# The routing map of a mixture-of-experts stage, read and turned inside the sixth shared batch instead of after it

### What does this kernel compute?

```python
def _L0_ffn_ref(x, gate_w, gate_b, w1, b1, w3, b3, w2, b2, sw1, sb1, sw3, sb3, sw2, sb2):
    ...
    idx = jax.lax.top_k(biased, TOP_K)[1]                      # 2 of 8 experts for each token
    cw = jnp.sum(jax.nn.one_hot(idx, E, dtype=x.dtype) * weights[..., None], axis=1)
    h1 = jnp.einsum('td,efd->etf', xt, w1) + b1[:, None, :]
    h3 = jnp.einsum('td,efd->etf', xt, w3) + b3[:, None, :]
    a = swiglu(h1 * h3)
    y = jnp.einsum('etf,edf->etd', a, w2) + b2[:, None, :]
    routed = jnp.einsum('te,etd->td', cw, y)
    sh = swiglu((xt @ sw1.T + sb1) * (xt @ sw3.T + sb3))
    shared = sh @ sw2.T + sb2
    return (routed + shared).reshape(inp_shape)
```

### What was edited?

SyncE reads the map before it waits for the sixth batch's sums, behind the store of the fifth. TensorE turns the map after the sixth batch's last first-layer products (`up`) and before its second-layer products (`down`); VectorE makes the lists after the sixth batch's last activation and before its sums (`keep_y`). GpSimd waits for the stores of the early batches only before its first adding transfer, and no longer before its first gather.

```diff
@@ sync
                 for n in range(EARLY):
                     if 3 + n <= EARLY:
                         load(3 + n)
+                    if n == EARLY - 1:
+                        sp.wait_ge(mapped, 16 * 2 * TB)
+                        sp.dma_start(mraw[:].rearrange("i p c -> i (p c)"),
+                                     scratch["map"].rearrange("(i p) c -> i (p c)", p=P)).then_inc(map_in, 16)
                     store(n, scratch["x2"])
                     if n + NR < EARLY:
                         load_res(n + NR)
-                sp.wait_ge(mapped, 16 * 2 * TB)
-                sp.dma_start(mraw[:].rearrange("i p c -> i (p c)"), scratch["map"].rearrange("(i p) c -> i (p c)", p=P)
-                             ).then_inc(map_in, 16)
                 sp.wait_ge(xgturned, ROUTED)
@@ gpsimd
                 pool.wait_ge(tok_done, 2)
                 pool.wait_ge(turned, EARLY + 1)
-                for i in range(NR):
-                    pool.wait_ge(r_out[i], 16 * len(range(i, EARLY, NR)))
                 for i in range(ROUTED + ADD):
...
                     m = i - ADD
+                    if m == 0:
+                        for n in range(NR):
+                            pool.wait_ge(r_out[n], 16 * len(range(n, EARLY, NR)))
                     if m >= 0:
@@ tensor, batches(lo, hi, turned_to)
                         up(n, 2)
                         up(n, 3)
+                    if lo == 0:
+                        turn_map()
                     down(hi - 1)
+
+                def turn_map():
+                    pe.wait_ge(map_in, 16)
+                    pe.wait_ge(xT_done, (EARLY + 1) * DK)
+                    for n in range(2):
+                        last = nc.tensor.transpose(atp[:, n * P:n * P + ROUTED], mraw[:, :, n],
+                                                   k["ident"][0:ROUTED, 0:ROUTED])
+                    last.then_inc(map_turned, 1)
@@ tensor, between the early batches and groups(pe, ...)
-                pe.wait_ge(xT_done, min(EARLY + 1, B) * DK)
+                pe.wait_ge(xT_done, (EARLY + 1) * DK)
                 pe.wait_ge(hh_done, EARLY * 4)
                 pe.wait_ge(res_done, EARLY * 2)
-                pe.wait_ge(map_in, 16)
-                for n in range(2):
-                    last = nc.tensor.transpose(atp[:, n * P:n * P + ROUTED], mraw[:, :, n], k["ident"][0:ROUTED, 0:ROUTED])
-                last.then_inc(map_turned, 1)
@@ vector, batches(lo, hi)
                         act_of(n, 1)
+                    if lo == 0:
+                        read_map()
                     keep_y(hi - 1)
+
+                def read_map():
+                    dve.wait_ge(map_turned, 1)
+                    nc.vector.tensor_scalar(row[:], atp[:, 0:ROUTED], float(B * S), None, ALU.min).then_inc(tok_done, 1)
+                    nc.vector.tensor_copy(tok[:], atp[:, 0:ROUTED]).then_inc(tok_done, 1)
+                    nc.vector.tensor_copy(cwT[:], atp[:, P:P + ROUTED]).then_inc(cwT_done, 1)
@@ vector, after batches(0, EARLY)
-                dve.wait_ge(map_turned, 1)
-                nc.vector.tensor_scalar(row[:], atp[:, 0:ROUTED], float(B * S), None, ALU.min).then_inc(tok_done, 1)
-                nc.vector.tensor_copy(tok[:], atp[:, 0:ROUTED]).then_inc(tok_done, 1)
-                nc.vector.tensor_copy(cwT[:], atp[:, P:P + ROUTED]).then_inc(cwT_done, 1)
                 dve.wait_ge(cwT_done, 1)
```

### What did one profiled run look like?

One profiled execution on the slowest core, in us unless ns is written; L12 is line 12 of the kernel. 1 busy time (PEld: TensorE's weight loads), 2 busy tenths in 40 slices (PEclk: granted clock), 3 DMA queues, 4 the chain that ended last, 5 costly groups with the idle time before them and its releaser, 6 DMA issues. The chain is left out here.

```text
span 1917.2 us, 39265 instructions
## 1 busy us (share of the span) xinstructions
PE 1686.3 (88%) x10124; PEld 1020.9 (53%) x10125; DVE 1346.0 (70%) x3882; ACT 1033.4 (54%) x2065; POOL 595.3 (31%) x710
## 2 busy tenths in 40 slices
PE   5883899999979959999999999868579799999998
PEld 3552455555446635555556555457435355555554
DVE  3774777777536759898899989734354388888884
ACT  1332576667735549999999999724322122222221
POOL 0013112221235311132213221055157245555541
PEclk8995899999989979999999999979689899999999
DMA  3998555655366753433443443169413223333334
GB/s 126 263 294 202 97 102 105 111 103 99 56 202 227 233 154 71 96 72 86 99 101 66 101 101 79 33 195 314 146 48 94 63 50 55 55 55 55 57 52 121
DMA packets 357215, 222.35 MB, mean 116 GB/s; under 512 B 219205, under 2 KB 333262, under 8 KB 357070
## 3 DMA queue, kind: packets, MB, share of 16 engines
q1 hardware_dynamic: 328470, 151.73, 31.9%
q0 software_dynamic: 28672, 69.75, 15.5%
HBM read 143.35 MB, written 80.81 MB: 117 GB/s over the span
## 5 line engine op out<-in xcount | busy, mean ns | idle before, releaser
L704 DVE CUSTOM_DVE_ANT_0 xa_neg<-xa_sc,kx_bias 128x512 f32<-128x512 f32 x512 | 337.5, 687 | 63.2 <-PE xa_sc L659 53.6
L751 ACT ACTIVATE xa_prob<-xa_neg,xa_nmax 128x512 f32<-128x512 f32 x512 | 352.3, 722 | 26.9 <-DVE xa_nmax L704 24.1
L669 PE MATMUL xa_ptp<-k_ident,xa_prob 128*128 128x128 f32 x2048 | 313.5, 275 | 3.1 <-ACT xa_prob L751 2.0
L1028 DVE CUSTOM_DVE_ANT_0 sa_neg<-sa_sc,kf_causal 128x128 f32<-128x128 f32 (+3 forms) x512 | 232.2, 488 | 86.1 <-PE sa_sc L950 77.2
L669 PEld LDWEIGHTS xa_ptp<-k_ident,xa_prob 128*128 128x128 f32 x2048 | 250.6, 142 | 65.4 <-issue 20.3
L1824 PE MATMUL ff_hp<-xk_w,ff_xgT 128*128 x576 | 260.8, 596 | 0.0
L1063 ACT ACTIVATE sa_pT<-sa_ring 128x512 f32<-128x512 f32 (+3 forms) x512 | 201.2, 444 | 103.7 <-PE sa_ring L989 95.1
L659 PE MATMUL xa_sc<-xa_ks,xa_qs 96*128 96x512 bf16 x512 | 198.1, 388 | 28.3 <-DMA xa_ks<-scratch_parts 28.2
L737 ACT COPY xa_pT<-xa_ptp 128x512 f32<-128x512 f32 x320 | 183.5, 574 | 0.0
L950 PE MATMUL sa_sc<-sa_ks,sa_qs 96*128 96x128 bf16 (+3 forms) x512 | 154.2, 313 | 19.7 <-DMA sa_ks<-scratch_parts 18.0
L1824 PEld LDWEIGHTS ff_hp<-xk_w,ff_xgT 128*128 128x128 f32 x576 | 104.5, 191 | 104.4 <-issue 104.4
(11 more groups left out here) (245 smaller groups left out, 2928.6 us busy)
## 6 DMA issues: line engine op xcount, KB each, us to landing
scratch_qkv<-ps_qkv SPq DMA_DIRECT2D x32, 384.0 KB, 3.1
scratch_parts<-ps_parts POOLq DMA_DIRECT2D x32, 384.0 KB, 3.8
scratch_parts<-pc_parts POOLq DMA_DIRECT2D x32, 384.0 KB, 2.7
ps_src<-scratch_qkv SPq DMA_DIRECT2D x64, 128.0 KB, 4.3
kx_mask<-in_mask_Bx1xSxS_ik_dram SPq DMA_DIRECT2D x8, 1024.0 KB, 8.0
rt_raw<-in_L_ffn_w_dram SPq DMA_DIRECT2D x16, 512.0 KB
sa_qs<-scratch_parts SPq DMA_DIRECT2D x32, 192.0 KB, 2.9
sa_qs<-scratch_parts SPq DMA_DIRECT2D x96, 64.0 KB, 2.7
```

The costliest lines, as they stand in the source:

```text
L669: last = nc.tensor.transpose(ptp[:, i % NPT, kt * P:(kt + 1) * P], prob[:, i % NP_, kt * P:(kt + 1) * P], k["ident"][:])
L704: nc.vector.tensor_tensor_reduce(out=neg[:, j % NA], in0=sc[:, bank_of(j)], in1=bias[:, t], scale=-1.0, scalar=HUGE, op0=ALU.add, op1=ALU. ...
L751: nc.scalar.activation(prob[:, j % NP_], neg[:, j % NA], ACT.Exp, bias=nmax[:, j % NM:j % NM + 1], scale=-1.0).then_inc(prob_done, 1)
L1028: nc.vector.tensor_tensor_reduce(out=neg[:, j % NSC, 0:W], in0=sc[:, j % NSC, 0:W], in1=k["causal"][:, t, 0:W], scale=-1.0, scalar=HUGE, o ...
```

### What were the times without the change?

| what | before |
| --- | --- |
| median of 3 runs | 1912.55 us (1908.97 to 1914.11) |
| profiled execution, its own time | 1918.79 us |
| span of the profile | 1917.2 us |
| TensorE matmul busy | 1686.3 us (88% of the span) |
| VectorE busy | 1346.0 us (70%) |
| ScalarE busy | 1033.4 us (54%) |
| GpSimd busy | 595.3 us (31%) |

### What happened to the run time?

Run time went down by 0.60%.

| | before | after |
| --- | --- | --- |
| median of 20 runs each | 1913.36 us | 1901.06 us |
| ratio, 95% interval | | 0.9940 (0.9928 to 0.9952) |
| span of the profile | 1917.2 us | 1898.7 us |

A forecast was written before the change was run, and what follows sets the result against it. TensorE was taken to bound the kernel on both sides of the change. The first expert product starting 10.4 us earlier plus 1.4 us of clock gave 1912.5 - 11.8, about 1901 us, range 1897 to 1906.

The forecast's parts named there:

- The map read lands in time and is turned in TensorE's own gap: Behind the fifth store: the 5.97 us read lands near 1507.5, and two small turns fit TensorE's wait until 1509.77.
- The reversal that was feared: Before the sixth batch's last product: map landing only at 1528 holds it 18 us, giving 1919 us; slower had chance 0.02.
- The second gather lands before the sixth batch's sums end: After lists near 1510.4, the second gather takes about 4 us and is there near 1514.6, before the sixth sum ends.
- What remains between the sums' end and the first expert product: After 1515.92: two turns, one copy, perhaps 1 us for register reads; first expert product starts near 1518, 10.4 us earlier.
- The gain reaches the end, and the moved wait costs nothing: Routed tiles stay TensorE-bound, so 11.8 us reaches the end; adding transfers come later than the moved store lands.
- The clock, 1.4 us for the first expert product: At the first expert product, 5.05 us before: with the hole closed it runs near full clock, worth 1.4 us more.

### Why was the prediction right, and where a step of it was missed?

**The cause.** In the kernel before, five steps stood in a row after the sixth batch's sums, while TensorE had nothing else to do: store issue, map read (5.97 us), turns and lists, two gathers (4.0 us), and the turns of the gathered tokens. They made a hole of 12.47 us between the sums' end and the first expert product. The change took all but the last of them out of this row, and 2.45 us stayed. That 10.02 us is the main cause; 1.61 us of clock come with it. The parts do not add. With only GpSimd's wait for the six stores moved behind its first gathers, the hole stayed 12.47 us and the ratio of the time to that of the kernel before was 1.0005. With the map read, turned and listed early but that wait left in place, the ratio was 0.9978 and the hole 8.50 us, since the gathers then stood behind the sixth store. With read and wait moved but turns and lists after the sums, it was 0.9954 and the hole 6.22 us. Only together do they give 2.45.

**The map read lands in time and is turned in TensorE's own gap: right.** TensorE waited 0.76 us for it, and after the turns still 1.50 us for VectorE's activation, so the sixth batch's last product was held by nothing new. The reversal that was feared, the map coming so late that TensorE stands before that product for it, did not come.

**The second gather lands before the sixth batch's sums end: missed by 0.1 to 0.2 us, without effect.** The forecast had it 1.3 us ahead of them. It was issued at 1506.43 us and landed 2.8 us later, near 1509.2; the sums had ended at 1509.08, because the product ahead of them took 1.69 us less than in the kernel before. TensorE needs this gather only for its second expert turn, at 1511.12 us. Its first expert turns waited for the sums and for ScalarE, and for no transfer.

**What remains between the sums' end and the first expert product, about 2.1 us: measured 2.45.** It is two turns, ScalarE's copy, and 1.00 us ahead of the first turn which the profile shows as issue, where the engine waits for nothing that is recorded. The prediction had about 1 us there for reading expert numbers into registers, a figure that no row gave. In the kernel with turns and lists after the sums, where the map's turns come first and those reads behind them, the first turn started 0.35 us after the sums; so about 0.65 of the 1.00 us fits the reads. The reads themselves are not in the trace.

**The gain reaches the end, and the moved wait costs nothing: right.** From the second expert product to the last sum it took 378.72 us after and 378.71 before. The sixth store was issued at 1509.10 us and landed 3.4 us later; the first adding transfer began at 1530.62 us and had waited for VectorE's result.

**The clock, 1.4 us for the first expert product: nearly right, measured 1.61.** The table by stretches of the kernel before (after the stretch its length and then the busy time and instructions of TensorE, its weight loads, VectorE, ScalarE and GpSimd; the third figure from the right is the granted clock, 0.50 being 1.2 GHz) shows two separate falls:

```profile
1509.77:1511.00 1.23, 1.23 (x6) 1.10 (x7) 0.00 (x0) 0.00 (x0) 0.00 (x0) 1.00 0.00 0
1511.00:1514.40 3.40, 3.40 (x10) 2.69 (x9) 0.69 (x1) 0.00 (x0) 0.00 (x0) 0.50 0.00 0
1514.50:1517.50 3.00, 0.68 (x3) 0.25 (x2) 0.69 (x1) 0.00 (x0) 0.00 (x0) 1.00 0.22 75
1518.00:1531.40 13.40, 4.83 (x10) 2.40 (x11) 0.67 (x4) 0.74 (x2) 5.80 (x6) 0.50 0.35 104
1531.60:1533.40 1.80, 1.80 (x7) 0.80 (x6) 0.00 (x0) 0.00 (x0) 0.00 (x0) 1.00 0.25 73
```

The second fall, from about 1518 to 1531.5 us, is the hole's: it came 2 us after the sums' end and was over only within the first expert product, which took 5.05 us instead of 3.44. In the four experiments, which kept a hole of 6 us or more, that product lost 1.83 us (early map, gathers waiting for the stores), 2.58 (only the wait moved), 1.33 (turns and lists late) and 2.51 (two idle turns added to the kernel before). The changed kernel stays at 1.00 from the sixth batch into the expert products:

```profile
1500.00:1507.00 7.00, 4.74 (x18) 2.99 (x17) 3.17 (x8) 1.05 (x2) 1.57 (x2) 1.00 0.17 43
1507.00:1515.20 8.20, 5.83 (x22) 3.19 (x21) 1.34 (x4) 0.74 (x2) 4.22 (x5) 1.00 0.50 154
```

The first fall lies within the sixth batch's last product, ahead of the hole, and is over before the hole begins. It made this product 5.42 us instead of 3.73, and that the changed kernel's trace is without it is luck as far as the runs show: the kernel with the map early and the gathers waiting has the same turns ahead of that product as the changed kernel and took 5.42 us, and the one with only the wait moved has none, as the kernel before, and took 3.73. Without these 1.69 us the change accounts for 10.02 + 1.61 = 11.6 us between the two traces, against a forecast of 11.8; the runs give 11.5 (9.2 to 13.8). That the forecast of 1901 us met 1901.06 so closely is more than this interval can promise.

### What carries over to other kernels?

Before a read-back through HBM is moved, list all that stands behind it in series and what else the last step waits for: here the early map brought 4.0 of the hole's 10.0 us until the gathers were freed of a store that they did not need, and freeing them was worth nothing until the map was early. Look for a place where the in-order engine already waits for somebody else; two turns of 0.44 us together fitted into a gap of 2.7 us and cost nothing. When two profiles differ, cut the span at a place that the change cannot reach before naming a gain: 5 of the 18.5 us between these two were there before the changed code began.

### What did the runs show of the hardware?

The same idle of TensorE did not always lower its clock. Before the sixth batch's last product it idled 2.70 us without any turn in three kernels, each time after a stretch at the full 2.4 GHz: with only the wait moved the granted clock stayed at 1.00 over the product, while in the kernel before and in the one with the lists late it was 0.69 and 0.68 on average, between the levels of 2.4 and 1.2 GHz. The table by stretches of the kernel with the wait moved:

```profile
1500.50:1503.10 2.60, 0.00 (x0) 0.00 (x0) 2.46 (x4) 0.00 (x0) 0.00 (x0) 1.00 0.00 0
1503.10:1507.00 3.90, 3.72 (x16) 2.96 (x16) 0.78 (x3) 0.00 (x0) 0.00 (x0) 1.00 0.00 0
```

and of the kernel with the lists late:

```profile
1499.00:1501.60 2.60, 0.00 (x0) 0.00 (x0) 2.47 (x4) 0.00 (x0) 0.00 (x0) 1.00 0.00 0
1501.60:1507.00 5.40, 5.35 (x16) 4.13 (x16) 0.69 (x1) 0.00 (x0) 0.00 (x0) 0.68 0.00 0
```

The gap itself is at 1.00 in both; the clock falls behind it or does not. In the kernel before it fell 1.2 us after TensorE had gone back to work (1509.77 to 1511.00 us, above).

At the end of the kernel all six traces have the same gap of 2.70 us once more, with the same code: the last product of the last shared batch took 3.73 us in five of them and 6.77 us in one, that of the kernel with the wait moved:

```profile
1898.60:1901.20 2.60, 0.00 (x0) 0.00 (x0) 2.43 (x4) 0.00 (x0) 0.00 (x0) 0.89 0.00 0
1901.30:1908.00 6.70, 6.70 (x16) 5.02 (x16) 0.69 (x1) 0.00 (x0) 0.00 (x0) 0.54 0.00 0
```

So behind twelve such gaps, three of them with two small turns inside, the product was slow four times, and once it lost 3.0 us. The Trainium skill, "TensorE: Matmul & The Clock Gate", Part 1, says that the window of the clock gate runs freely and is not reset when the kernel starts, so that the point of the transition depends on where in the window the first matmul lands. These traces, 3.73 and 6.77 us after the same idle of the same code, are in line with a moment that the code does not set; they do not show the window itself, and why one trace fell on one side stays open. So a difference of 1.7 us in a single product should not be put down to an edit.
